# Three running sums in one HBM tensor in place of four tensors, in a graph layer of a GNN and expert kernel

### Which function is being tuned?

```python
x = x + gnn(layernorm(x), edge_weight, W, b, src, dst)
x = x + ffn(layernorm(x)[None], ...)[0]

def gnn(x, vals, W, b, rows, cols):      # a self edge of weight 1 for each node is added
    xs = (x @ W + b) * deg[:, None] ** -0.5     # deg: sum of vals by cols
    agg = segment_sum(xs[cols] * vals[:, None], rows)   # rows = src: random; cols = dst: sorted
    return agg * deg[:, None] ** -0.5
```

### What was edited?

The four tensors become one tensor of three buffers (KB = 3). Chunk number n = 4b + j (batch b) goes to buffer n mod 3; the buffer's first row is added to the row numbers once, ahead of the loop, from a row of offsets that GpSimd's iota makes. Each chunk waits until the chunk three before it has landed, in place of the one four before. Three buffers are cleared and read back in place of four. In the even slots of the read-back VectorE adds buffers 0 and 1 and TensorE adds buffer 2 and that sum; in the odd slots TensorE adds all three and VectorE adds none. In the diff the new semaphore and one more count of the clears are left out.

```diff
     EREST = E - QFULL * G * P
     EPAD = G * P - EREST
     K = 4
+    KB = 3
     NB = Q * G // K
     DUMMY = NT * P
     ROWS = DUMMY + P
...
     CT = NT // XCH
 
     table_d = nc.dram_tensor("table_d", [N, D], fp32, kind="Internal").ap()
-    sums_d = [nc.dram_tensor(f"sums{k}_d", [ROWS, D], fp32, kind="Internal").ap() for k in range(K)]
+    sums_all = nc.dram_tensor("sums_d", [KB * ROWS, D], fp32, kind="Internal").ap()
+    sums_d = [sums_all[k * ROWS:(k + 1) * ROWS, :] for k in range(KB)]
     starts_d = nc.dram_tensor("starts_d", [Q, G // K], i32, kind="Internal").ap()
 
     with ExitStack() as ctx:
...
         slow_row = part(arena, D + P, [P])
         slow_of, slow_to_i = (part(arena, 2 * D + n, [1], i32) for n in range(2))
         slow_step, slow_src, slow_to = (part(arena, 2 * D + 2 + n, [1]) for n in range(3))
+        to_rows = part(scratch, room, [Q - HQ, G])
+        turn_of = -(-NBC * K // KB)
+        to_sums = part(scratch, room + NBC * K, [turn_of * KB])
+        assert room + NBC * K + turn_of * KB <= 5 * GP
         same = part(scratch, 5 * GP, [2, K, P])
         placed = part(scratch, 6 * GP, [2, K, P])
         mixT = part(scratch, 7 * GP, [2, K, P])
         junk = part(scratch, 8 * GP, [2 * K, P])
 
         SL = 4
-        back = part(arena, 0, [SL * K, 2 * D])
+        back = part(arena, 0, [SL * KB, 2 * D])
         flat = edge[:, :, :, :].rearrange("p a q g -> p (a q g)")
         hs = part(flat, 0, [4, D])
         z = part(flat, 0, [K, D])
...
 
             sp.wait_ge(s_x, 16 * XCH)
             sp.wait_ge(s_zero, 1)
-            for k in range(K):
+            for k in range(KB):
                 v = sums_d[k].rearrange("(p r) d -> p (r d)", p=P)
                 n = ROWS * D // P // ZCH
                 for c in range(ZCH):
...
 
             def read_back(p, slot, n=2):
 
-                for k in range(K):
+                for k in range(KB):
                     v = sums_d[k][bass.ds(p * (2 * P), n * P), :] if not isinstance(p, int) else sums_d[k][p * 2 * P:(p * 2 + n) * P, :]
-                    sp.dma_start(back[:, slot * K + k, 0:n * D].rearrange("p (j d) -> p j d", d=D),
+                    sp.dma_start(back[:, slot * KB + k, 0:n * D].rearrange("p (j d) -> p j d", d=D),
                                  v.rearrange("(j p) d -> p j d", p=P)).then_inc(s_back[slot], 16)
 
             for slot in range(SL):
...
             tiles_of_x(pool, pool_rows)
 
             pool.wait_ge(s_dis, 1)
+            nc.gpsimd.iota(to_sums, [[0, turn_of], [ROWS, KB]], base=0, channel_multiplier=0,
+                           allow_small_or_imprecise_dtypes=True).then_inc(s_turns, 1)
             for c in range(XCH):
                 v = dis[:, c * CT:(c + 1) * CT]
                 nc.gpsimd.tensor_tensor(v, v, half_power[:, 0:CT], ALU.pow).then_inc(s_dis, 1)
 
-            pool.wait_ge(s_cleared, 16 * ZCH * K)
+            pool.wait_ge(s_cleared, 16 * ZCH * KB)
             pool.wait_ge(s_flag, 1)
 
             def scatter(b, n):
...
                 for j in range(K):
                     if j % 2 == 0:
                         pool.wait_ge(s_sums, 2 * b + j // 2 + 1)
-                    wait_from(pool, s_scat[j], 16 * b)
+                    wait_from(pool, s_scat[(j + 1) % K], 16 * (b + (j + 1) // K))
                     if not isinstance(b, int):
                         pool.sem_inc(s_go, 1)
                     pool.indirect_dma_start(
-                        out=sums_d[j], out_offset=bass.IndirectOffsetOnAxis(ap=rows_to[:, n, j:j + 1], axis=0),
+                        out=sums_all, out_offset=bass.IndirectOffsetOnAxis(ap=rows_to[:, n, j:j + 1], axis=0),
                         in_=sums[:, n * K + j, :], in_offset=None, compute_op=ALU.add).then_inc(s_scat[j], 16)
 
             def gather(b, n):
...
                     pool.wait_ge(s_slow, now(4))
                     pool.sem_inc(s_go, 1)
                     pool.indirect_dma_start(
-                        out=sums_d[0], out_offset=bass.IndirectOffsetOnAxis(ap=slow_to_i, axis=0),
+                        out=sums_all, out_offset=bass.IndirectOffsetOnAxis(ap=slow_to_i, axis=0),
                         in_=slow_rows, in_offset=None, compute_op=ALU.add).then_inc(s_slow_out[part_of], 16)
                     pool.wait_ge(s_slow_out[part_of], 16 * P * c + 16 * r + (16 - 16 * P * CC * part_of))
 
...
             me.link(nc.vector.tensor_scalar(far[:, 1:2], far[:, 1:2], 0.5, None, ALU.is_gt))
             nc.vector.tensor_copy(flag_i[:, :], far[:, 1:2]).then_inc(s_flag, 1)
             rest_of = placeT[:, HQ:Q, :]
+            dve.wait_ge(s_turns, 1)
+            me.add(nc.vector.tensor_tensor(to_rows.rearrange("p q g -> p (q g)"), srcT[:, HQ:Q, :].rearrange("p q g -> p (q g)"),
+                                           to_sums[:, 0:NBC * K], ALU.add))
             me.add(nc.vector.tensor_scalar(far[:, 3:4], far[:, 1:2], -1.0, 1.0, ALU.mult, ALU.add))
             me.link(nc.vector.tensor_scalar(spare, rest_of, -1.0, lane[:, 0:1], ALU.mult, ALU.add))
             me.link(nc.vector.scalar_tensor_tensor(out=rest_of, in0=spare, scalar=far[:, 1:2], in1=rest_of, op0=ALU.mult, op1=ALU.add))
...
                 for k in range(K):
                     wait_from(dve, s_scat[k], 16 * (b - S4 + 1))
                 nc.vector.tensor_tensor(rows_to[:, n, :].unsqueeze(2), shift[:, m, :].unsqueeze(2),
-                                        chunks(srcT, ks, qq), ALU.add).then_inc(s_to, 1)
+                                        chunks(to_rows, ks, slice(q - HQ, q - HQ + 1) if isinstance(q, int) else bass.ds(2 * i + n // 2, 1)), ALU.add).then_inc(s_to, 1)
 
             dve.wait_ge(s_hidx, 1)
-            dve.wait_ge(s_cleared, 16 * ZCH * K)
+            dve.wait_ge(s_cleared, 16 * ZCH * KB)
             hot_w = wT.rearrange("p q g -> p (q g)")
 
             def column(v, k, c):
...
                 me.add(nc.vector.tensor_copy(rowstat[:, tt, 1:2], shiftm[:, 2 * s:2 * s + n, :]))
 
             def add_two(p, slot, turn):
-                dve.wait_ge(s_back[slot], 16 * K * turn)
-                a, c = (back[:, slot * K + k, :] for k in range(2))
+                if slot % 2:
+                    return
+                dve.wait_ge(s_back[slot], 16 * KB * turn)
+                a, c = (back[:, slot * KB + k, :] for k in range(2))
                 nc.vector.tensor_tensor(a, a, c, ALU.add).then_inc(s_pair, 1)
 
             def new_rows(p, slot, n=2, before_it=True, two_before=True):
...
                     last.then_inc(s_ht, 1)
 
             def sums_of(p, slot, turn, n=2):
-                pe.wait_ge(s_back[slot], 16 * K * turn)
+                pe.wait_ge(s_back[slot], 16 * KB * turn)
                 wait_from(pe, s_used, p - SL + 1)
                 to = bank[4 + slot][:, 0:n * D]
-                for k in (2, 3):
-                    mm(to, ident[:, :], back[:, slot * K + k, 0:n * D], start=(k == 2), stop=False)
-                pe.wait_ge(s_pair, p + 1)
-                mm(to, ident[:, :], back[:, slot * K, 0:n * D], start=False, stop=True).then_inc(s_summed, 1)
+                of = (2, 1, 0) if slot % 2 else (2, 0)
+                for k in of:
+                    if slot % 2 == 0 and k == 0:
+                        pe.wait_ge(s_pair, (SL // 2) * turn - (SL // 2 - 1) + slot // 2)
+                    last = mm(to, ident[:, :], back[:, slot * KB + k, 0:n * D], start=(k == 2), stop=(k == 0))
+                last.then_inc(s_summed, 1)
 
             assert NP % SL == 0
             for p in range(SL):
```

More of the change, by code:

```diff
@@ L352, in gnn_ffn_kernel @@
         s_of = sem("s_of")
+        s_turns = sem("s_turns")
         s_mix, s_mixT = sem("s_mix"), sem("s_mixT")
@@ L952, in _ @@
             act.wait_ge(s_table, 16 * (XCH + 1 - EARLY))
-            act.wait_ge(s_cleared, 16 * ZCH * K)
+            act.wait_ge(s_cleared, 16 * ZCH * KB)
             turns(act, act_turn)
```

### What does the profiler show before the change?

How to read it: one execution, slowest core, us unless ns; L and a number is a source line. 1 busy time by engine, 2 the same in 40 slices (tenths; PEclk the granted TensorE clock), 3 DMA queues, 4 the chain that set the end, 5 groups by cost and what they waited for, 6 DMA issues and landing times.

```text
span 1674.1 us, 32575 instructions
## 1 busy us (share of the span) xinstructions
PE 1443.3 (86%) x8152; PEld 1154.3 (69%) x8152; DVE 1308.5 (78%) x4705; ACT 641.7 (38%) x1673; POOL 1122.8 (67%) x868
## 2 busy tenths in 40 slices
PE   5999967789988878899999999989644959999996
PEld 4777755455555656787888878878532428999996
DVE  5888859899988877887888988888423976777876
ACT  6777553222222222333333333333220655444443
POOL 6111228888888888888888888888883213666776
PEclk9999969999999897999999999999876979999998
DMA  9920057777676777777777777777768940000000
GB/s 292 411 119 0 1 170 90 98 97 90 85 91 88 88 91 89 102 104 98 99 106 100 102 100 99 104 96 97 94 74 223 333 127 15 25 25 25 25 25 28
DMA packets 161772, 172.64 MB, mean 103 GB/s; under 512 B 16053, under 2 KB 155746, under 8 KB 161672
## 3 DMA queue, kind: packets, MB, share of 16 engines
q0 software_dynamic: 78336, 71.34, 38.3%
q1 hardware_dynamic: 81472, 98.40, 17.9%
q10 hardware_dynamic: 1864, 1.85, 0.4%
HBM read 61.20 MB, written 110.32 MB: 102 GB/s over the span
## 4 chain that ended last, share of the span: by engine, by line
PE 34%; DMA 29%; issue 14%; POOL 9%; DVE 8%; ACT 2%; DVEq 1%; POOLq 1%; SPq 0%; ACTq 0%
DMA sums_d<-arena,rows_to 27%; POOL sums_d L650 8%; PE bank L1808 8%; PE bank L1795 8%; PE bank L1579 6%; PE bank L1594 3%; PE bank L1692 2%; PE bank L1659 1%; PE bank L1681 1%; PE bank L1754 1%; DVE hT L1200 1%; ACT h L898 1%; DMA arena<-sums_d 1%; DVE h L1232 1%; PE bank L1586 1%
## 5 line engine op out<-in xcount | busy, mean ns | idle before, releaser
L650 POOL DMA_INDIRECT sums_d<-arena,rows_to x544 | 853.7, 1569 | 195.0 <-issue 113.8
L1659 PE MATMUL bank<-arena,hT 128*128 128x256 f32 x1088 | 274.6, 398 | 0.0
L919 ACT COPY arena<-bank 128x512 f32<-128x512 f32 x272 | 159.4, 586 | 294.8 <-PE bank L1659 270.8
L617 POOL TENSOR_TENSOR rstd<-var,half_power 128x1 f32<-128x1 f32 (+2 forms) x87 | 63.6, 731 | 273.4 <-ACT var L850 139.6
L1659 PEld LDWEIGHTS bank<-arena,hT 128*128 128x128 f32 x1088 | 209.3, 201 | 27.9 <-issue 0.3
L912 ACT COPY hT<-bank 128x512 f32<-128x512 f32 x136 | 79.7, 586 | 310.2 <-PE bank L1649 310.2
L1669 PE MATMUL bank<-h,hT 128*128 128x294 f32 (+2 forms) x480 | 145.1, 398 | 49.7 <-DVE h L1232 45.3
L1649 PEld LDWEIGHTS bank<-hT 128*128 128x128 f32 x1088 | 146.9, 199 | 52.7 <-issue 38.0
L1649 PE MATMUL bank<-hT 128*128 128x128 f32 x1088 | 153.1, 286 | 19.3 <-issue 13.6
L1252 DVE TENSOR_SCALAR h<-iota,hT 128x128 f32<-128x128 f32 x441 | 162.1, 369 | 0.0
L1200 DVE TENSOR_SCALAR hT<-iota,edge 128x128 f32<-128x128 f32 x544 | 159.0, 375 | 0.0
(11 more groups left out here) (241 smaller groups left out, 3076.2 us busy)
## 6 DMA issues: line engine op xcount, KB each, us to landing
sums_d<-hT SPq DMA_DIRECT2D x40, 640.0 KB, 11.1
arena<-sums_d SPq DMA_DIRECT2D x96, 256.0 KB, 4.1
arena<-table_d SPq DMA_DIRECT2D x136, 128.0 KB, 2.5
sums_d<-arena,rows_to POOLq DMA_INDIRECT x544
h<-table_d SPq DMA_DIRECT2D x54, 128.0 KB, 3.4
out_dram<-edge SPq DMA_DIRECT2D x12, 512.0 KB
table_d<-h SPq DMA_DIRECT2D x6, 896.0 KB, 4.2
x<-in_x_dram SPq DMA_DIRECT2D x5, 896.0 KB
```

What stands on the lines that cost most here:

```text
L650: pool.indirect_dma_start(out=sums_d[j], out_offset=bass.IndirectOffsetOnAxis(ap=rows_to[:, n, j:j + 1], axis=0), in_=sums[:, n * K + j, : ...
L919: nc.scalar.copy(sums[:, n * K + 2 * c:n * K + 2 * c + 2, :], bank[2 + c][:, :].rearrange("p (k n) -> p k n", n=D)).then_inc(s_sums, 1)
L1659: last = mm(bank[2 + c][:, (j % 2) * D:(j % 2 + 1) * D], mixT[:, n % 2, j, :], window[:, n * K + (j if gathered else 0), :], start=True, s ...
```

### How long did it take before?

| what | us |
|---|---|
| time, median of 3 (1674.73 to 1674.88) | 1674.87 |
| profiled execution, its own time | 1675.71 |
| span of the profiled execution | 1674.1 |
| PE / DVE / POOL busy | 1443.3 / 1308.5 / 1122.8 |
| ACT busy | 641.7 |
| first indirect add issued at | 249.0 |
| last indirect add issued at | 1266.8 |

### What was expected?

GpSimd was taken to bound the adds, and TensorE, VectorE and DMA at once the read-back. Minus 8 us in the read-back plus 1 to 2 us at the start gave -6 us: 1669.0 us, range 1661 to 1678.

### What happened to the run time?

The edit hardly moved the run time (+0.36%).

| | before | after |
|---|---|---|
| time, median of 7 runs of each, us | 1674.73 (1672.02 to 1675.49) | 1679.70 (1678.41 to 1684.22) |
| ratio, 95% interval | | 1.0036 (1.0025 to 1.0046) |
| profiled execution, its own time | 1675.71 | 1680.62 |
| its span | 1674.1 | 1679.0 |

A forecast was written before the change was run, and what follows sets the result against it.

The forecast's parts named there:

- the read-back was to give 8 us: Read-back after the indirect adds: 7 us less over 25 steps and about 1 us less to fill the first slots.
- the start to cost 1 to 2: Ahead of the loop: iota and one add to the row numbers cost about 1 us, summed as 1 to 2.
- the adds nothing: Indirect adds, about 1020 us: GpSimd itself is the bound, one add every 1.87 us, so the stage keeps its length.
- The step that failed: Indirect adds: three in flight allow a 5.6 us landing, the last took 3.75 us, so the third buffer's wait is met.
- its strongest rival: Adds landing later than 5.6 us make GpSimd wait: 1722 us, or 1680 us; slower by over 0.2% had chance 0.15.
- The cut of bytes, matmuls and additions: Read-back step: bytes cut to 3/4, TensorE to 2.75 us, half of VectorE's 0.69 us addition gone, leaving 2.63 us.
- a step of 2.85 to 2.95 us: Read-back: each step falls from about 3.2 us, 0.3 us less in 25 steps, 7 us.
- filling the first slots: Start of the read-back: filling the first slots takes about 1 us less.
- the fewer clears move no end: Buffer clears: fewer of them change no end time, as they are done long before the first add.

### Why was the prediction wrong?

The forecast was 1669 us, 6 us faster: the read-back was to give 8 us, the start to cost 1 to 2, and the adds nothing. The kernel became about 6 us slower, 1.0036 times the time (1.0025 to 1.0046).

**The main cause is the wait for the add three before.** With that wait put alone into the kernel before, with its four tensors, the kernel took 1678.41 against 1672.47 us, 1.0037 times (1.0023 to 1.0051), as much as the whole change. The step that failed was this: adds go out every 1.87 us, three in flight allow a landing of 5.6 us, the one that I looked at took 3.75 us, so the wait is met in time. Its arithmetic left out three things. First, an add began 0.77 to 0.79 us after the landing that held it, while the sequencer passes the wait, counts and hands the add over; so the limit is 5.6 - 0.8 = 4.8 us. Second, I had one landing, the last of all; over the 544 adds of either kernel the median is 3.85 us, but nine are over 4.8 us. Third, GpSimd's sequencer itself pauses now and then, about every seventh turn of the loop: 1.87 us where 0.52 us is usual.

In the kernel before the limit was 7.5 - 0.8 = 6.7 us, its latest landing took 6.36 us, and all its 543 gaps are 0.30 to 0.31 us. In the changed kernel 12 gaps are longer than 0.4 us, and the gaps have 5.9 us in sum over 0.31 us. Six of the 12 follow a late landing, four a long pause of the sequencer and two a shorter one. The kernel before has the four long pauses too (at 661.7 us, for one) with the usual gap of 0.30 us behind them, because there the wait had been passed earlier. From the first add to the last the trace has 7.3 us more: 5.9 us of gaps and 1.4 us in which the adds keep GpSimd busy (855.1 against 853.7 us).

The forecast did name this path, as its strongest rival, and priced it at 11 us, 1680 us in all, with a tenth of the adds late by 0.2 us. It was 2% of them, by half a microsecond. That its price met the 1679.70 us measured is luck: the gaps cost 5.9 us, and a dearer start and a smaller gain in the read-back made up the rest. The rival also asked for landings later than 5.6 us; in the changed kernel's trace only two are (5.75 and 5.76 us). The mistake was the limit of 5.6 us for one of 4.8, and to leave out the sequencer's pauses.

**The start was sized too small.** I had put about 1 us on the iota and the addition. From `dis`, the sums of edge weights by node, to the first add the traces have 48.4 us in place of 44.4. The iota took 2.70 us, and it stands ahead of the powers of `dis` that GpSimd computes, on which everything up to the first add waits; they ended 2.4 us later. The other 1.6 us came later, between the first read of the table and the first add, while TensorE's granted clock fell back from 2.4 to 1.2 GHz for 3.4 us. Of the three traces with the iota ahead of the powers two have this fall (10.4 us from the first read to the first add in both), and of the five others none (8.8 to 9.2 us). Whether the iota brings it on or it is chance isn't shown, with one trace of each kernel.

With the iota moved behind the powers the changed kernel had 44.4 us again. In the timed runs the move gave it 1.3 us, within the scatter. With four buffers in the one tensor the iota ahead of the powers took 1.0033 times the kernel before (1.0021 to 1.0046), behind them 1.0011 (1.0002 to 1.0020), a difference of 3.7 us (0.22% of 1674.7), but the two were timed on different chips and their traces show only 0.7 us of it. On one chip, four tensors with the iota ahead took 1679.32 us and one tensor of four buffers with the iota behind 1677.02, 2.3 us less, and the traces agree with 2.2 us. So the iota's place costs something, and how much stays open. VectorE, too, was slower beside the iota. Its timeline in the changed kernel and then with the iota moved:

```profile
203.49 8.89 DVE L1145 TENSOR_SCALAR arena<-hT 128x240 bf16<-128x240 bf16 x49
```

```profile
203.50 6.51 DVE L1145 TENSOR_SCALAR arena<-hT 128x240 bf16<-128x240 bf16 x49
```

The same 49 instructions took 2.4 us more beside the iota of 2.70 us, and 1.0 us more (7.47 us) beside those of 1.28 us. The Trainium skill, GPSIMD Engine Reference, section Specifications, says that GpSimd shares its SBUF interfaces with VectorE and that they contend when VectorE is in a 2-port mode or has two inputs in SBUF; the trace agrees with a collision (8.89 against 6.51 us), and no run shows which mode was in use.

**The read-back was sized too large.** The cut of bytes, matmuls and additions was right, and the sign too: alone it made the kernel 0.9977 times as long (0.9968 to 0.9986), 3.8 us, and the traces have 4.7 us less from the last add to the first expert matmul. I had expected a step of 2.85 to 2.95 us in place of 3.2, 7 us in 25 steps, by adding up the work of the busiest engine, and 1 us from filling the first slots. The work was added up rightly (TensorE 2.7 and VectorE 2.6 us a step, as forecast), but the step is 3.13 to 3.14 us, where the kernel before had 3.17: the 17 steps behind the fourth gave 0.7 us. Some 4 us came from filling the slots and the first steps instead, so that the sum was nearer than its two terms by luck. Before, TensorE's work alone filled the step; with the load gone, a ring of dependencies sets it. The transposes of a pair, the sum of an odd slot (2.59 us, unchanged, since there TensorE does all three), VectorE's update and statistics, ScalarE's norm and the next transposes come round in 6.27 us for two pairs, while TensorE is busy 21.44 and VectorE 21.09 of 25 us. The sharing by pairs halves TensorE's extra load on average, but the ring goes through the step that got no relief.

**The one tensor doesn't cost by itself.** Four tensors with the iota and the addition kept took 1.0029 times (1.0019 to 1.0039); one tensor of four buffers with the iota moved, on the same chip, 1.0011 (1.0002 to 1.0020). Landings have their median at 3.84 to 3.85 us in all kernels. That the fewer clears move no end was right in so far as nothing waits for them in either trace.

**The sum.** Timed alone: wait +0.37%, the iota ahead of the powers +0.22%, the offsets with one tensor +0.11%, the read-back -0.23%: together +0.47%, beside 0.36% (0.25 to 0.46) measured; each term is uncertain by 0.1 to 0.15%, so they agree, but only so far.

**What stays open.** In the three profiled kernels without the addition's array the adds keep GpSimd busy for 851.3 to 853.7 us, in the five with it 853.9 to 855.6 us: some 2 us, seen in one profile of each; the 0.11% above may be the same thing. Why was not tried. Nor was why the sequencer pauses, or whether the iota ahead of the powers brings on the fall of TensorE's clock. Nor was what makes the late landings: around the one of 334.44 us own rows, near rows and windows load and the DMA share is over 0.9, and within it and five more of the changed kernel's nine a 16 KB packet of an instruction queue runs, but that is coincidence in time and no run took it away. The wait alone also cost 6 us by the clock while its trace shows 4.6 us of gaps; the difference is within the interval.

### What carries over to other kernels?

Before a ring of buffers is made shallower, take the limit from the trace as period times depth less the time from a landing to the next start, and hold it against the late landings of the whole stage, not against one or the median: here 2% of late cases cost the gain. Depth that looks idle also hides the pauses of the issuing sequencer. When several engines are at their limit together, work taken from them gives only what the dependency ring behind them leaves, so read the length of that ring first. Set-up work for a later loop belongs behind whatever feeds the critical path, not at the point where its inputs happen to be ready.

### What did the runs show of the hardware?

- From the landing that holds it, an indirect add issued by GpSimd begins 0.77 to 0.79 us later; the add itself keeps GpSimd 1.57 us on average and mostly 1.54 us for 128 rows of 1 KB, and the least gap between two is 0.30 us.
- GpSimd's sequencer pauses for 1.86 us now and then between two of its own instructions, where 0.52 us is usual: four times, 205 to 210 us apart, in the kernel before and in the changed one, about seven turns of the loop. With four adds in flight the gap between the adds stays 0.30 us, with three it grows to 0.5 to 1.2 us.
- In the changed kernel one instruction of the 128x128 fp32 matmuls took 0.42 us while TensorE's granted clock was at 1.2 GHz (from 245.9 us) and 0.28 us at 2.4 GHz (at 241 us).
- An iota of 128x546 with an inner count of three took 2.70 us, one of 128x544 with an inner count of four 1.27 to 1.28 us. Which of the two differences did it was not tried. The shorter one, in the one tensor of four buffers with the iota moved:

```profile
218.57 1.27 POOL L644 IOTA hT<- 128x544 f32 x1
```
